# Expert tiles of a routed feed-forward: the gate weights copied to fixed buffers and held still in TensorE, the tokens moving

## The chip, the cores and the metric

One core of a Trainium2 chip runs the whole program as one launch. The metric is the device time of that launch in microseconds, lower is better. The engines are TensorE (PE, with its weight loads shown apart as PEld), VectorE (DVE), ScalarE (ACT), GpSimd (POOL) and SyncE (SP). Each runs its own program; semaphores order them against each other.

## What is computed

The input is 32 sequences of 128 tokens of 128 features, float32. Two layers follow each other, each adding its result to x. The first is a modulated attention and a mixture-of-experts attention with 16 experts. The second makes a conditioned copy of each token (several layer norms scaled by looked-up rows, and a small network) and puts it through a routed feed-forward: 8 experts, each token goes to its two best. The change lies in this last part:

```python
logits = xf @ router_w.T
routing = jax.nn.softmax(logits, axis=-1)
top_w, top_i = lax.top_k(routing, K)             # E = 8, K = 2
top_w = top_w / jnp.sum(top_w, axis=-1, keepdims=True)
...
g = jnp.einsum('nd,ehd->neh', xf, w_gate)        # 128 -> HID = 256
u = jnp.einsum('nd,ehd->neh', xf, w_up)
h = jax.nn.silu(g) * u
y = jnp.einsum('neh,edh->ned', h, w_down)        # 256 -> 128
out = jnp.einsum('ned,ne->nd', y, combine)
```

## The kernel before

**Routed rows.** The 4096 tokens, twice each, are sorted by expert into rows of a DRAM tensor (`sorted`) by POOL's indirect writes. The sorted rows are cut into 71 tiles of 128 rows, numbered t = 0 to 70, and each tile belongs to one expert. Tiles 0 to 24, 25 to 40 and 41 to 70 are mapped to experts in three phases, as the blocks of tokens become routed; DVE works out the map and leaves each tile's expert number in SBUF (`tile_expert`). Within a phase the expert of a tile is known only at run time, so PE reads that number into a register (line 897) and uses it as an index into the weights `w_ff`, which lie in SBUF for all experts: for each, 512 columns of gate and up and 256 of down.

**One tile before the change**, with t the tile whose rows are turned in this step. SP loads its 128 rows (`xs`) four steps earlier.

- PE `tile_turned(t)`: turns xs to features on the partitions (line 595, a helper that all turns share); ACT copies it to `xt`.
- PE `tile_gate(t-1)`: one matmul, xt held still, 512 weight columns moving, into bank 1 or 2 (line 909). Tokens are on the partitions of the result. Then PE loads the next tile's expert number.
- ACT `silu(t-1)` of the gate half into `sg` (line 1972); DVE `hide(t-1)`: sg times the up half into `hp` (line 1599).
- PE `hidden_turned(t-2)`: two turns of hp into bank 6 (line 595); ACT `hidden_copied(t-2)` takes them to `hT` (line 1978).
- PE `tile_down(t-3)`: two matmuls of hT with the down weights into bank 4 (line 929); ACT `result(t-3)` scales them by the routing weight into `res` (line 1984).
- POOL `spread_results(t-4)`: an indirect write of res to the rows named in `dest` (line 2126). DVE `tile_dest(t)` makes dest (line 1591).

After the tiles, SP loads the two results of each token back (`parts`) and DVE adds them to x (`add_result`, line 1607, two additions a block of 512 tokens), and SP stores the output. Blocks 0 to 5 are loaded and added from step 214 on, two steps apart, while the last tiles still run; blocks 6 and 7 come at the end.

**What sets the order.** Every engine runs one loop over steps g = -40 to 229 and does the stages due at g in the order in which they are written; there is no scheduler. Tile t is turned at step 150 + t. The second layer's conditioning and routing of the 8 blocks start at steps 102 to 160, so its last blocks run in the same steps as tiles 0 to 33. On DVE the helper `weave` puts a few instructions of the norms or of the routing behind each instruction of a tile's stage. Waits are on semaphores that count a stage's finished tiles; a wait stops the engine's whole program.

Of the kernel before, what the change touches and what calls it, by code (L numbers as in the profile page):

```python
# [10 lines left out]
ALU = mybir.AluOpType  # L11
# [107 lines left out]
def col(j):  # L119
    return slice(j * P, (j + 1) * P)  # L120
# [35 lines left out]
GATHER, CLEARS = (2, 3, 5, 6), 30  # L156

TILES_AT = 150
LOAD_A = TILES_AT + UPTO[2] + REST + 5
ADD_A, ADD_B = LOAD_A + 4, TILES_AT + MTILES + 4  # L160
FIRST, END = XS, TILES_AT + MTILES + 8
# [7 lines left out]
def build(nc, ins, out, ctx):  # L169
# [27 lines left out]
    def several(n, where, layer, name, shape, dt=F32):  # L197
        return [at(where, layer, f"{name}{k}", shape, dt) for k in range(n)]
# [160 lines left out]
    xs = several(XS_RING, R, 1, "xs", [P, ROW])  # L359
    xt = several(2, R, 1, "xt", [P, P])  # L360
    sg = several(2, R, 1, "sg", [P, HID])
    hp = several(2, R, 1, "hp", [P, HID])
    hT = several(2, R, 1, "hT", [P, HID])
    res = several(RES_RING, R, 1, "res", [P, P])
    dest = at(R, 1, "dest", [P, MTILES], U32)
# [95 lines left out]
    xs_copied = signal("xs_copied", "t")  # L461
    gated = signal("gated", "t")
    silued, hidden = signal("silued", "t"), signal("hidden", "t")
    h_turned, h_copied = signal("h_turned", "t"), signal("h_copied", "t")
    downed = signal("downed", "t")
    weighed = signal("weighed", "t")
    dest_made = signal("dest_made", "t")
# [123 lines left out]
    def _(e):  # L591
# [308 lines left out]
        def tile_gate(t):  # L900
            w.wait_ge(ff_loaded, 16 * E1)
            if t in UPTO:
                load_expert(t)
            w.wait_ge(*xs_copied.at(t, "t"))
            if t > 1:
                w.wait_ge(*hidden.at(t - 2, "t"))
            elif t == 1:
                w.wait_ge(*out_act.at(NBLK - 1, "e55"))
            e.matmul(bank[1 + t % 2], xt[t % 2], w_ff[:, expert_of[t], 0:2 * HID], start=True, stop=True).then_inc(  # L909
                *gated.up(t, "t"))  # L910
            if t + 1 not in UPTO:
                load_expert(t + 1)

        def hidden_turned(t):
            w.wait_ge(*hidden.at(t, "t"))
            if t > 0:
                w.wait_ge(*h_copied.at(t - 1, "t"))
            for i in range(2):
                ins_ = turn(bank[6][:, col(i)], hp[t % 2][:, col(i)])
            ins_.then_inc(*h_turned.up(t, "t"))  # L920

        def tile_down(t):
            w.wait_ge(*h_copied.at(t, "t"))
            if t > 0:
                w.wait_ge(*weighed.at(t - 1, "t"))
            else:
                w.wait_ge(*out_act.at(NBLK - 1, "e63"))
            for i in range(2):
                ins_ = e.matmul(bank[4][:, 0:P], hT[t % 2][:, col(i)], w_ff[:, expert_of[t], col(4 + i)], start=i == 0,
                                stop=i == 1)  # L930
            ins_.then_inc(*downed.up(t, "t"))

        setup()
        for g in range(FIRST, END):
            out_block, out_step = block_at(g, PROJ_OUT, 16)
            if g % 16 == 0 and out_block >= 0:
                project_out(out_block, out_step)
            if 0 <= g < NZ0:
                project_hi(g)
            due(g, KEYS, keys)  # L940
            due(g, TURNED, keys_turned)
            due(g, O_TURNED, values_turned)
            due(g, OUTS, outs)
            due(g, LOGITS, logits)
            due(g, WT, weights_turned)
            due(g, SCORES, scores)
            due(g, PT, p_turned)
            due(g, VT, v_turned)
            due(g, PV, values)
            if g % 16 and out_block >= 0:  # L950
                project_out(out_block, out_step)
            if 0 <= g < NZ0:
                project_lo(g)
            if g == MLP:
                cond_first()
            if g == MLP + 1:
                cond_second()
            if g == MLP + 3:
                cond_turned()
            if g == MLP + 4:  # L960
                cond_base()
            if g == MLP + 6:
                cond_bias()
            t = tile_at(g, 0)
            if t >= 0:
                tile_turned(t)
            t = tile_at(g, 1)
            if t >= 0:
                tile_gate(t)
            t = tile_at(g, 2)  # L970
            if t >= 0:
                hidden_turned(t)
            t = tile_at(g, 3)
            if t >= 0:
                tile_down(t)
            cond_due(g, H2, second)
            cond_due(g, YT, y_turned)
            cond_due(g, ROWS, rows_turned)
            cond_due(g, ROUTER, router)
            cond_due(g, RANK, rank)  # L980
            cond_due(g, F1, turned_1)
            cond_due(g, F2, turned_2)
            cond_due(g, TAB, lambda b: table(b, 2))
            cond_due(g, TAB + 1, lambda b: table(b, 1))
            cond_due(g, F0, turned_0)
            cond_due(g, TAB0, lambda b: table(b, 0))
            mix_due(g)

    @block.vector
    def _(e):  # L990
# [598 lines left out]
        def tile_dest(t):  # L1589
# [2 lines left out]
                *dest_made.up(t, "t"))  # L1592
            yield True

        def hide(t):
            w.wait_ge(*silued.at(t, "t"))
            if t > 1:
                w.wait_ge(*h_turned.at(t - 2, "t"))
            e.tensor_tensor(hp[t % 2], sg[t % 2], bank[1 + t % 2][:, HID:2 * HID], ALU.mult).then_inc(  # L1599
                *hidden.up(t, "t"))  # L1600
            yield True

# [11 lines left out]
        for g in range(FIRST, END):  # L1614
# [46 lines left out]
                g, STATS1, norm_x)  # L1661
            choice, placing = cond_due(g, CHOOSE, choose), cond_due(g, PLACE, place)
            weave(tile_due(g, 0, tile_dest), (norm_3, 2), (norm_1, 2))
            weave(tile_due(g, 1, hide), (norm_3, 5), (norm_1, 5), (norm_2, 5), (choice, 6), (placing, 2))
            for phase, last in enumerate(LAST_BLOCKS):
                if g == COND_AT[last] + MAP:
# [12 lines left out]
    def _(e):  # L1679
# [291 lines left out]
                w.wait_ge(*hidden.at(t - 2, "t"))  # L1971
            e.activation(sg[t % 2], bank[1 + t % 2][:, 0:HID], ACT.Silu).then_inc(*silued.up(t, "t"))  # L1972

        def hidden_copied(t):
            w.wait_ge(*h_turned.at(t, "t"))
            if t > 1:
                w.wait_ge(*downed.at(t - 2, "t"))
            e.activation(hT[t % 2], bank[6][:, 0:HID], ACT.Copy).then_inc(*h_copied.up(t, "t"))

        def result(t):  # L1980
            w.wait_ge(*downed.at(t, "t"))
            if t >= RES_RING:
                w.wait_ge(res_written[t % RES_RING], 16 * (t // RES_RING))
            e.activation(res[t % RES_RING], bank[4][:, 0:P], ACT.Copy, bias=0.0,  # L1984
                         scale=xs[t % XS_RING][:, P + 1:P + 2]).then_inc(*weighed.up(t, "t"))

        setup()
# [1 line left out]
        for g in range(FIRST, END):  # L1989
            due(g, QT, attention_in)  # L1990
            if 0 <= g + 2 < NZ0:
                round_z(g + 2)
            due(g, O_TURNED, outs_scaled)
            due(g, OUTS, outs_out)
            due(g, SQUARE, square)
            due(g, GATE_EXP, route_exp)
            due(g, W_TOK, weights_out)
            due(g, WT, weights_copied)
            due(g, SOFT, soft)
            due(g, PT, p_copied)  # L2000
            due(g, VT, v_copied)
            due(g, PV, values_hi)
            due(g, XS, inputs_scaled)
            due(g, KEYS, keys_out)
            due(g, TURNED, keys_copied)
            for c in weights_due(g):
                weight(c)
            due(g, X0, x0_copied)
            if g == EARLY:
                mirror_early()  # L2010
            if g == EARLY + 1:
                exponents_early()
            due(g, MIRROR, mirror_due)
            due(g, EXP, exponents)
            b, k = block_at(g, PROJ_OUT, 16)
            if b >= 0:
                weigh_out(b, k)
            if g == AW:
                cond_weights()
            if g == MLP + 1:  # L2020
                cond_hidden()
            if g == MLP + 4:
                cond_copied()
            t = tile_at(g, 0)
            if t >= 0:
                tile_copied(t)
            t = tile_at(g, 1)
            if t >= 0:
                silu(t)
            t = tile_at(g, 2)  # L2030
            if t >= 0:
                hidden_copied(t)
            t = tile_at(g, 3)
            if t >= 0:
                result(t)
            cond_due(g, RANK, choice_tanh)
            cond_due(g, Z3, normalised_out)
            cond_due(g, Z2, normalised_pn)
            cond_due(g, Z1, normalised_x)
            cond_due(g, YT, y_out)  # L2040
            cond_due(g, F1, features_1)
            cond_due(g, F2, features_2)
            cond_due(g, F0, features_0)
            cond_due(g, MIX, mlp_in)
            cond_due(g, COPIES, rows_copied)

    @block.gpsimd
    def _(e):
# [81 lines left out]
        for g in range(FIRST, END):  # L2130
# [14 lines left out]
                gather(TILES * b + GATHER.index(k))  # L2145
            if g == MLP:
                tables_zeroed()
            t = tile_at(g, 4)
            if t >= 0:
                spread_results(t)  # L2150
            cond_due(g, CHOOSE, rows)
# [221 lines left out]
```

## Time and profile before

| | |
|---|---|
| median of 3 runs | 789.4 us (787.71 to 790.32) |
| profiled execution, its own time | 789.33 us |
| its span, first to last instruction | 787.5 us |
| mean granted clock of PE | 0.971 of full speed |
| PE busy | 656.4 us (83%) |
| DVE busy | 618.7 us (79%) |
| ACT busy | 539.5 us (69%) |
| POOL busy | 509.3 us (65%) |

The expert tiles lie in the last quarter of the span: the first gate matmul starts at 615.2 us, the last at 769.8. Busy shares of the whole span say little about them, as other stages fill the first 600 us. A line of the page gives a group of like instructions, its busy time and the mean of one; a timeline gives merged instructions in order, and what the engine waited for in brackets. Float32 matmuls show as several records each; a record's duration includes the pipeline's fill, so the distance from start to start is what one costs in a row.

### The profile page before, as it was taken

To read this page: it belongs to the slowest core of one execution; us is meant where nothing else is said; L and a number is where in the kernel's file an instruction comes from. 1 tells how busy PE (TensorE), PEld (TensorE's weight loads), DVE (VectorE), ACT (ScalarE), POOL (GpSimd) and SP (SyncE) were. 2 spreads that over 40 slices of the span, in tenths; PEclk is the share of its full clock that TensorE was granted. 3 is DMA by queue.
4 is the path that set the end of the run, shared out by engine and by line. 5 is a ranking of instruction groups with operands and counts; after the bars stand their busy time and mean duration, and the time that the engine had idled before them with its cause. 6 is when DMAs were issued, how large, how long until landed. Compare 5 with 4: busy or idle time off the path is not lost.

```text
span 787.5 us, 12280 instructions
## 1 busy us (share of the span) xinstructions
PE 656.4 (83%) x3092; PEld 488.2 (62%) x3092; DVE 618.7 (79%) x1776; ACT 539.5 (69%) x1531; POOL 509.3 (65%) x464
## 2 busy tenths in 40 slices
PE   2132787999999999999799999997776987989992
PEld 1020665877878778778578767775454665656661
DVE  2998988889999999999979976977679778462344
ACT  4454444677988888888468778767777677656771
POOL 3887799797796996977845334554223166677653
PEclk9999999999999999999889999999979899999996
DMA  7601586756557656576267665216012132233366
GB/s 225 226 1 55 138 183 146 181 157 143 160 135 167 135 138 166 141 138 164 79 137 195 153 142 158 81 48 228 28 45 74 45 99 61 71 85 89 89 208 200
DMA packets 91780, 100.60 MB, mean 128 GB/s; under 512 B 8496, under 2 KB 67152, under 8 KB 91584
## 3 DMA queue, kind: packets, MB, share of 16 engines
q1 hardware_dynamic: 85856, 86.71, 43.0%
q0 software_dynamic: 5856, 13.12, 5.1%
q8 instruction: 26, 0.43, 0.2%
q14 instruction: 42, 0.34, 0.2%
HBM read 66.36 MB, written 33.44 MB: 127 GB/s over the span
## 4 chain that ended last, share of the span: by engine, by line
PE 33%; DVE 25%; POOL 19%; issue 11%; ACT 11%; DMA 1%; SPq 0%; POOLq 0%; DVEq 0%; ACTq 0%
POOL av_l L2063 10%; POOL zl_l L2069 5%; PE bank L668 4%; PE bank L669 4%; PE bank L675 4%; PE bank L595 3%; PE bank L909 3%; ACT terms L1867 3%; POOL planes L2126 3%; DVE sc_l L1052 2%; DVE z_l L1206 2%; DVE osum_l L1093 2%; PE bank L727 2%; PE bank L729 2%; PE bank L728 2%
## 5 line engine op out<-in xcount | busy, mean ns | idle before, releaser
L2069 POOL TENSOR_TENSOR zl_l<-z_l,zh_l 128x512 fp32r<-128x512 f32 x128 | 165.0, 1292 | 100.2 <-ACT zh_l L1817 95.7
L1867 ACT ACTIVATE terms<-bank,w_out_l 128x128 f32<-128x128 f32 x512 | 165.0, 507 | 48.8 <-PE bank L729 47.2
L2063 POOL TENSOR_TENSOR av_l<-sc_l,kd_l 128x512 f32<-128x512 f32 x126 | 151.3, 1224 | 18.4 <-ACT sc_l L1759 11.1
L668 PE MATMUL bank<-zh_l,wqkvhi_l 128*128 128x512 f32 x384 | 156.8, 408 | 7.2 <-ACT zh_l L1817 5.8
L669 PE MATMUL bank<-zh_l,wqkvlo_l 128*128 128x512 f32 x384 | 154.1, 401 | 0.0
L675 PE MATMUL bank<-zl_l,wqkvhi_l 128*128 128x512 f32 x384 | 114.4, 406 | 9.8 <-POOL zl_l L2069 9.6
L2126 POOL DMA_INDIRECT planes<-res_l,dest_l x71 | 70.1, 988 | 65.7 <-ACT res_l L1984 39.5
L1817 ACT ACTIVATE zh_l<-z_l 128x512 fp32r<-128x512 f32 x128 | 85.3, 667 | 33.3 <-DVE z_l L1206 24.9
L1206 DVE TENSOR_TENSOR z_l<-bank,w_all_l 128x512 f32<-128x512 f32 x128 | 87.0, 681 | 6.9 <-POOL zl_l L2069 4.3
L668 PEld LDWEIGHTS bank<-zh_l,wqkvhi_l 128*128 128x128 f32 x384 | 73.7, 192 | 27.7 <-issue 10.6
L675 PEld LDWEIGHTS bank<-zl_l,wqkvhi_l 128*128 128x128 f32 x384 | 70.6, 190 | 32.6 <-POOL zl_l L2069 17.0
L1093 DVE TENSOR_REDUCE osum_l<-av_l 128x32 f32<-128x512 f32 x128 | 82.4, 677 | 9.6 <-POOL av_l L2063 9.4
L669 PEld LDWEIGHTS bank<-zh_l,wqkvlo_l 128*128 128x128 f32 x384 | 73.9, 193 | 16.1 <-issue 0.7
L1599 DVE TENSOR_TENSOR hp_l<-sg_l,bank 128x256 f32<-128x256 f32 x71 | 29.7, 419 | 62.3 <-ACT sg_l L1972 57.0
L909 PE MATMUL bank<-w_ff_l,xt_l 128*128 x142 | 73.8, 602 | 0.0
L727 PE MATMUL bank<-wohi_l,oh_l 128*128 128x512 f32 x128 | 64.4, 503 | 6.9 <-ACT terms L1867 6.7
L1245 DVE TENSOR_REDUCE x<-terms 128x128 f32<-128x1152 f32 x32 | 43.0, 1345 | 15.6 <-ACT terms L1867 15.6
L729 PE MATMUL bank<-wohi_l,ol_l 128*128 128x512 f32 x128 | 51.8, 405 | 0.0
L728 PE MATMUL bank<-wolo_l,oh_l 128*128 128x512 f32 x128 | 51.7, 404 | 0.0
L2109 POOL DMA_INDIRECT sorted<-yx,pos_l x32 | 31.3, 979 | 29.7 <-DVE yx L1457 20.8
L2109 POOL DMA_INDIRECT sorted<-yx_l,pos_l x32 | 31.4, 980 | 29.3 <-DVE yx_l L1457 20.5
L595 PEld LDWEIGHTS bank<-const,hp_l 128*128 128x128 f32 x142 | 19.4, 142 | 49.1 <-DVE hp_l L1599 27.4
(302 smaller groups left out, 1445.0 us busy)
## 6 DMA issues: line engine op xcount, KB each, us to landing
w_all_l<-w_rows SPq DMA_DIRECT2D x128, 256.0 KB, 3.6
sorted<-zero_row SPq DMA_DIRECT2D x30, 585.0 KB, 7.4
xs_l<-sorted SPq DMA_DIRECT2D x71, 65.0 KB
pw_rows<-pw_row_l SPq DMA_DIRECT2D x32, 128.0 KB, 2.6
pw_l<-pw_rows SPq DMA_DIRECT2D x8, 512.0 KB, 4.0
parts_l<-planes SPq DMA_DIRECT2D x8, 512.0 KB, 4.6
w_ff_l<-in_w_ff SPq DMA_DIRECT2D x8, 384.0 KB, 6.5
xT_l<-in_xT SPq DMA_DIRECT2D x8, 256.0 KB, 3.8
```

Source lines behind the costliest of these rows:

```text
L668: e.matmul(bank[i], wqkv[0][:, k, i, :], zh[n % RING], start=k == 0, stop=False)
L669: e.matmul(bank[i], wqkv[1][:, k, i, :], zh[n % RING], start=False, stop=False)
L675: ins_ = e.matmul(bank[i], wqkv[0][:, k, i, :], zl[n % RING], start=False, stop=k == E0 - 1)
L727: e.matmul(ob, hi, wo[0][:, es, :], start=True, stop=False)
L909: e.matmul(bank[1 + t % 2], xt[t % 2], w_ff[:, expert_of[t], 0:2 * HID], start=True, stop=True).then_inc(*gated.up(t, "t"))
L1093: e.tensor_reduce(osum[:, j, HD * h0:HD * (h0 + QH)].rearrange("p (h d) -> p h d", d=HD), av[n % 4].rearrange("p (h d s) -> p h d s", s=HE ...
L1206: e.tensor_tensor(z[n % 3], bank[3], w_all[n % W_RING], ALU.mult).then_inc(*z_made.up(n, "z"))
L1817: e.activation(zh[n % RING], z[n % 3], ACT.Copy).then_inc(*z_rounded.up(n, "z"))
L1867: e.activation(terms[four // 2][:, :, n % 8], ob[:, col(i)], ACT.Copy, bias=0.0, scale=w_out[b % 2][:, j, n:n + 1]).then_inc(*out_act.up(b ...
L2063: e.tensor_tensor(dst, p, v, ALU.mult).then_inc(*av_made.up(av_count(b, n)[0], "av"))
L2069: e.tensor_tensor(zl[n % RING], z[n % 3], zh[n % RING].bitcast(F32), ALU.subtract).then_inc(*z_split.up(n, "z"))
L2126: e.indirect_dma_start(planes, bass.IndirectOffsetOnAxis(ap=dest[:, t:t + 1], axis=0), res[t % RES_RING], None).then_inc(res_written[t % R ...
```

## The change

DVE gets a new stage, `fetch(t)`, in step 150 + t behind `tile_dest(t)` and ahead of `hide(t-1)`. It copies the expert's 512 columns of gate and up weights from `w_ff` into one of two fixed buffers `wg` (which take the place of hp), as a reduction over an axis of one, indexed by a register, and then loads the next tile's expert number into that register. `tile_gate` waits for the fetch and does four matmuls of 128 columns: a block of wg held still, the tile's tokens (xt) moving. The result has inner units on the partitions and tokens in the columns, two blocks for gate and two for up. So `hide` writes hT directly; `hidden_turned` and `hidden_copied` are gone. `tile_down` moves up one step (`DOWN = 2`), with it `result` and POOL's write, and writes bank 6 in place of bank 4.

```diff
+DOWN = 2
...
-    hp = several(2, R, 1, "hp", [P, HID])
+    wg = several(2, R, 1, "wg", [P, 2 * HID])
...
             w.wait_ge(*xs_copied.at(t, "t"))
+            w.wait_ge(*fetched.at(t, "t"))
             if t > 1:
                 w.wait_ge(*hidden.at(t - 2, "t"))
...
-            e.matmul(bank[1 + t % 2], xt[t % 2], w_ff[:, expert_of[t], 0:2 * HID], start=True, stop=True).then_inc(
-                *gated.up(t, "t"))
+            for i in range(4):
+                ins_ = e.matmul(bank[1 + t % 2][:, col(i)], wg[t % 2][:, col(i)], xt[t % 2], start=True, stop=True)
+            ins_.then_inc(*gated.up(t, "t"))
...
-        def hidden_turned(t):
+        def tile_down(t):
             w.wait_ge(*hidden.at(t, "t"))
-            if t > 0:
-                w.wait_ge(*h_copied.at(t - 1, "t"))
-            for i in range(2):
-                ins_ = turn(bank[6][:, col(i)], hp[t % 2][:, col(i)])
-            ins_.then_inc(*h_turned.up(t, "t"))
...
+        def load_fetched(t):
+            phase, n = phase_of(t)
+            w.wait_ge(*maps[phase].at(0, "e"))
+            k = e.value_load(tile_expert[phase][0:1, n:n + 1], min_val=0, max_val=E1 - 1)
+            fetched_of[t] = bass.DynSlice(k, 1)
+
+        def fetch(t):
+            w.wait_ge(ff_loaded, 16 * E1)
+            if t in UPTO:
+                load_fetched(t)
+            if t > 1:
+                w.wait_ge(*gated.at(t - 2, "t"))
+            e.tensor_reduce(wg[t % 2], w_ff[:, fetched_of[t], 0:2 * HID].rearrange("p a c -> p (a c)").unsqueeze(2),
+                            AX, ALU.add).then_inc(*fetched.up(t, "t"))
+            if t + 1 not in UPTO:
+                load_fetched(t + 1)
+            yield True
+
         def hide(t):
             w.wait_ge(*silued.at(t, "t"))
             if t > 1:
-                w.wait_ge(*h_turned.at(t - 2, "t"))
-            e.tensor_tensor(hp[t % 2], sg[t % 2], bank[1 + t % 2][:, HID:2 * HID], ALU.mult).then_inc(
+                w.wait_ge(*downed.at(t - 2, "t"))
+            e.tensor_tensor(hT[t % 2], sg[t % 2], bank[1 + t % 2][:, HID:2 * HID], ALU.mult).then_inc(
...
             weave(tile_due(g, 0, tile_dest), (norm_3, 2), (norm_1, 2))
+            weave(tile_due(g, 0, fetch), (norm_3, 2), (norm_1, 2))
             weave(tile_due(g, 1, hide), (norm_3, 5), (norm_1, 5), (norm_2, 5), (choice, 6), (placing, 2))
```

Three places in the engines' programs show what stands in a row. Names end in the number of a buffer; ISA is a register instruction of the sequencer. The first is DVE at tile 2's first step, among the norms (stats, mean_var, rstd) and the routing (before, places) of two blocks. Before:

```order
L1406 TENSOR_TENSOR fT_l_158<-fT_l_158,bank 128x512 [waits feat_pe,feat_act]
L1591 TENSOR_TENSOR dest_l_232<-xs_l_196,p_l_141 128x1 [waits xs_loaded2]
L1325 BN_STATS stats_l_150<-x 128x6 [waits norm_act]
L1325 BN_STATS stats_l_150<-x 128x6
L1599 TENSOR_TENSOR hp_l_209<-sg_l_207,bank 128x256 [waits silued]
L1325 BN_STATS stats_l_150<-x 128x6 x2
L1329 BN_AGGR mean_var_l_152<-stats_l_150 128x2 [waits norm_dve]
```

And now; the lines of the changed file differ by a few:

```order
L1398 TENSOR_TENSOR fT_l_158<-fT_l_158,bank 128x512 [waits feat_pe,feat_act]
L1583 TENSOR_TENSOR dest_l_232<-xs_l_196,p_l_141 128x1 [waits xs_loaded2]
L1317 BN_STATS stats_l_150<-x 128x6 [waits norm_act]
L1317 BN_STATS stats_l_150<-x 128x6
L1601 ISA [waits gated]
L1601 TENSOR_REDUCE wg_l_208<-w_ff_l_127 128x512
L1592 TENSOR_LOAD tile_expert_l_191
L1592 ISA x2
L1317 BN_STATS stats_l_150<-x 128x6 x2
L1611 TENSOR_TENSOR hT_l_211<-sg_l_207,bank 128x256 [waits silued]
L1321 BN_AGGR mean_var_l_152<-stats_l_150 128x2 [waits norm_dve]
```

The copy and the register load stand between tile_dest and the hide of the tile before; two instructions of the norm, woven behind the fetch, have come ahead of that hide as well.

The second is DVE in the last tiles, where a block's results (parts) are added to x. Before:

```order
L1599 TENSOR_TENSOR hp_l_209<-sg_l_207,bank 128x256 [waits h_turned,silued]
L1607 TENSOR_TENSOR x<-x,parts_l_235 128x512 [waits parts_loaded0]
L1607 TENSOR_TENSOR x<-x,parts_l_235 128x512 [waits x_added]
L1591 TENSOR_TENSOR dest_l_232<-xs_l_199,p_l_141 128x1 [waits xs_loaded5,x_added]
L1599 TENSOR_TENSOR hp_l_208<-sg_l_206,bank 128x256 [waits h_turned,silued]
```

And now:

```order
L1611 TENSOR_TENSOR hT_l_211<-sg_l_207,bank 128x256 [waits downed,silued]
L1619 TENSOR_TENSOR x<-x,parts_l_235 128x512 [waits parts_loaded0]
L1619 TENSOR_TENSOR x<-x,parts_l_235 128x512 [waits x_added]
L1583 TENSOR_TENSOR dest_l_232<-xs_l_199,p_l_141 128x1 [waits xs_loaded5,x_added]
L1601 ISA [waits gated]
L1601 TENSOR_REDUCE wg_l_209<-w_ff_l_127 128x512
L1592 TENSOR_LOAD tile_expert_l_193
L1592 ISA x2
L1611 TENSOR_TENSOR hT_l_210<-sg_l_206,bank 128x256 [waits downed,silued]
```

Every step has a copy and a register load more, ahead of its hide; the additions stand where they stood.

The third is PE in the steady run of the last tiles. Before, a step and the next one's down:

```order
L595 MATMUL bank<-const,xs_l_202 128x128 [waits xs_copied,xs_loaded8]
L909 ISA
L909 MATMUL bank<-w_ff_l_127,xt_l_205 128x512
L897 TENSOR_LOAD tile_expert_l_193
L897 ISA x2
L595 MATMUL bank<-const,hp_l_208 128x128 [waits h_copied,hidden]
L595 MATMUL bank<-const,hp_l_208 128x128
L929 ISA [waits weighed]
L929 MATMUL bank<-w_ff_l_127,hT_l_211 128x128
L929 ISA
```

And now:

```order
L596 MATMUL bank<-const,xs_l_200 128x128 [waits xs_copied,xs_loaded6]
L912 MATMUL bank<-xt_l_205,wg_l_209 128x128 [waits fetched]
L912 MATMUL bank<-xt_l_205,wg_l_209 128x128 x3
L898 TENSOR_LOAD tile_expert_l_193
L898 ISA x2
L924 ISA [waits weighed,hidden]
L924 MATMUL bank<-w_ff_l_127,hT_l_210 128x128
L924 ISA
L924 MATMUL bank<-w_ff_l_127,hT_l_210 128x128
```

The two turns of hp are gone from between the gate and the down matmuls, the gate is four matmuls with wg held still and waits for the fetch, and the register load on PE remains, as the down weights are still indexed.

## Rows read from the trace of the kernel before

**Rows 1.** By stretch: us, busy and (x) of PE PEld DVE ACT POOL, PEclk, DMA, GB/s

```profile
610.00:636.40 26.40, 24.30 (x116) 16.14 (x115) 19.72 (x100) 18.54 (x58) 7.68 (x8) 0.90 0.26 71
636.40:661.80 25.40, 22.72 (x127) 15.58 (x126) 18.47 (x102) 18.53 (x55) 15.91 (x17) 1.00 0.26 72
...
707.00:735.00 28.00, 28.00 (x146) 18.86 (x146) 7.40 (x31) 19.22 (x65) 21.26 (x23) 0.94 0.31 89
```

**Rows 2.** Who waited for whom, 615 to 690: us in total, times, longest

```profile
DVE hp_l L1599 <- ACT sg_l L1972: 17.6, 14, 3.0
...
PE bank L595 <- DVE hp_l L1599: 6.2, 5, 1.9
```

**Rows 3.** Chain of waits in order of time, 610 to 707: start, us, what

```profile
625.39 0.15 DVE dest_l L1591
...
638.61 0.22 PE bank L595 x2
...
705.79 0.16 DVE dest_l L1591
...
706.34 0.44 PE bank L595 x2
```

**Rows 4.** PE in order of time, 727.8 to 729.8: start, us, instruction, x records

```profile
727.81 0.38 PE L595 MATMUL bank<-const,hp_l 128*128 128x128 f32 x2
728.02 0.61 PE L929 MATMUL bank<-w_ff_l,hT_l 128*128 x4
728.47 0.27 PE L595 MATMUL bank<-const,xs_l 128*128 128x128 f32 x1
728.58 1.02 PE L909 MATMUL bank<-w_ff_l,xt_l 128*128 x2
729.44 0.38 PE L595 MATMUL bank<-const,hp_l 128*128 128x128 f32 x2
```

**Rows 5.** The page's groups, one line: busy us, mean ns of one, idle before

```profile
L1093 DVE TENSOR_REDUCE osum_l<-av_l 128x32 f32<-128x512 f32 x128 | 82.4, 677 | 9.6 <-POOL av_l L2063 9.4
```

**Rows 6.** Chain of waits at 370 and at 624: start, us, what

```profile
370.55 1.18 DVE osum_l L1093 x2
...
624.41 0.02 DVEq L81
```

**Rows 7.** Line 897 in 728.2 to 729: ns min/median/max, first and last start

```profile
L897 PEldq TENSOR_LOAD <-tile_expert_l x1: 297/297/297, 728.0 to 728.0; - x1
L897 PEldq FUSED_REGOPS  x1: 151/151/151, 728.4 to 728.4; - x1
L897 PEldq SEQ_ASSERT  x1: 18/18/18, 728.6 to 728.6; - x1
```

**Rows 8.** DVE in order of time, near 624 and from 759: start, us, instruction

```profile
624.12 1.35 DVE L1245 TENSOR_REDUCE x<-terms 128x128 f32<-128x1152 f32 x1
...
759.49 0.42 DVE L1599 TENSOR_TENSOR hp_l<-sg_l,bank 128x256 f32<-128x256 f32 x1 [1.15 <-ACT sg_l L1972]
759.83 1.41 DVE L1607 TENSOR_TENSOR x<-x,parts_l 128x512 f32<-128x512 f32 x2
...
771.09 0.42 DVE L1599 TENSOR_TENSOR hp_l<-sg_l,bank 128x256 f32<-128x256 f32 x1
```

**Rows 9.** ACT in order of time, the last result; in brackets the idle time

```profile
773.84 0.37 ACT L1984 ACTIVATE res_l<-bank,xs_l 128x128 f32<-128x128 f32 x1 [0.99 <-PE bank L929]
```

**Rows 10.** POOL in order of time: start, us, instruction, [idle before <-releaser]

```profile
624.42 0.98 POOL L2126 DMA_INDIRECT planes<-res_l,dest_l  x1 [25.86 <-ACT res_l L1984]
...
727.22 0.96 POOL L2126 DMA_INDIRECT planes<-res_l,dest_l  x1 [0.30 <-issue]
...
772.20 1.47 POOL L2126 DMA_INDIRECT planes<-res_l,dest_l  x1 [0.31 <-issue]
...
775.75 0.95 POOL L2126 DMA_INDIRECT planes<-res_l,dest_l  x1 [0.30 <-issue]
```

**Rows 11.** Line 909, its weight loads: ns min/median/max, first and last start

```profile
L909 PEld LDWEIGHTS bank<-w_ff_l,xt_l x142: 186/192/337, 615.1 to 769.3; 128*128 128x128 f32 x142
```

## What the change will do to the time: the prediction

> **What bounds the kernel now.** The change touches only the expert tiles of the second layer, which run from 615 us to the end, so I read that stretch alone. First the table by stage [rows 1]. From 610 to 707 no engine is full: PE is busy for 22.72 us of 25.40, DVE for 18.47, ACT for 18.53. The tiles run there between the norms, the routing and the last attention blocks. From 707 on PE is busy for all of its 28.00 us, and DVE only for 7.40. So there are two regimes, and the same edit has opposite signs in them: the change gives DVE work and takes work from PE.
>
> Next, who waits in the first regime [rows 2]: DVE stands in front of the hide for 17.6 us in 14 pauses (room for more DVE work), and PE waits for the hide in 5 places, 6.2 us (no room there). The chain of waits [rows 3] shows which of the two counts: between 610 and 707 it passes through DVE's tile_dest 7 times (first 625.39, last 705.79) and through PE's two turns of hp 13 times (first 638.61, last 706.34). The fetch is put right behind tile_dest.
>
> For the second regime, PE in order of time [rows 4]: a step is 1.63 us from turn to turn (727.81 to 729.44). The starts split it into hp's turns 0.21, down 0.45, the turn of xs 0.11 and the gate 0.86. DVE between the last tiles [rows 8]: the hide of tile 70, the last, starts at 771.09, that of tile 63 at 759.49, so these seven steps take 11.60, with four additions (1.44 to the next instruction) between them. ACT and POOL close the chain [rows 9, 10].
>
> **The price of a fetch on DVE.** The copy is a reduction over an axis of one, from 128x512 float32 in SBUF. The nearest row reduces the same 128x512 input [rows 5]: 677 ns of one, and 1.18 us for two in the chain, 0.59 each [rows 6]. It writes 32 columns where the copy writes 512; the input is what it streams, so I take 0.59. The register load does not run on DVE's datapath. On PE the same three instructions take 0.30, 0.15 and 0.02 us and start over 0.6 us [rows 7], so about 0.70 until the next can go. On DVE the sequencer was at work at 624.41 while a reduction that started at 624.12 ran for 1.35 us [rows 6, 8], so the load should run under the copy. Then the next instruction comes at 0.70, the longer of the two. Bounds: 0.59, where the sequencer comes free sooner, and 0.80, where the copy is a little longer or does not start at once. I take 0.70, since it is the row of the same instructions. Nobody but the hide is queued behind the fetch. Its wait on gated(t-2) is long satisfied: PE runs one tile behind.
>
> **Stretch 610 to 707 (tiles 0 to 33): +4.6.** 34 fetches of 0.70 are 23.8 us of new DVE work; the 14 pauses can take back 17.6, which leaves 6.2. The old chain gives a floor: 7 fetches on it, less 13 pairs of turns at 0.19 net (below): 4.9 - 2.5 = +2.4. Carried from tile to tile (0.70 added ahead of each hide, each pause giving back at most its length, and only where what ends it is not itself late) I get 2.6 at the fifth hide, 5.4 near 669, 3.5 at 699 and 4.9 at 705.79, less 0.3 for the turns at 706.34, where PE is slow (0.44 for two). So +4.6; with 0.59 a fetch it is +3.0, with 0.80 +6.7. The woven fetch also brings up to four norm instructions ahead of a hide. They are moved, not added; at nothing, since the chain follows the norm itself there.
>
> **Tail, tiles 34 to 63: -5.5.** PE loses two turns, 0.21 to 0.22 a step. The gate becomes four matmuls of 128 columns, each with its own weights. Down is the row for that: two such matmuls stand as four records in 0.45, 0.112 each, every one with its own weight load [rows 4]. Eight are 0.894 against 0.86, so +0.03. Net -0.19, and the step becomes 1.44. DVE fits under it: dest 0.08, fetch 0.70, hide 0.34 are 1.12. From tile 34 to 63 there are 29 steps: -5.5. ACT loses a copy a tile; it isn't the bound, so nothing.
>
> The Trainium skill, "TensorE: Matmul & The Clock Gate", section Back-to-back issue gap, puts a stream of weight load and 128-column matmul at about 81 ns each, not the 56 that the columns alone give. Taking a float32 matmul as four passes, an estimate by that page makes the gate 16 x 81 ns = 1.30 us, the step 1.85 and the tail slower by about 6 us. The row of down (0.112 for what would be two passes) stands against it; what would follow is the rival on weight loads.
>
> **Last seven tiles: +1.2.** Here the four additions share DVE with seven hides and six fetches: 4 x 1.44 + 7 x 0.34 + 6 x (0.08 + 0.70) = 12.82 against 11.60. PE no longer sets the pace there, so the turns give nothing.
>
> **After the last hide: -1.6 and -0.8.** From the hide of tile 70 (771.09) to its result on ACT (773.84) pass 2.75 us: turn, copy, down [rows 8, 9]. Without turn and copy it is hide 0.42, down 0.45 and hand-overs, about 1.15: -1.6. From the result to its indirect write (775.75) pass 1.91 [rows 10], because POOL's two issues before it, beside DVE's additions, took 1.47. With the results further apart I take 1.12, the delay of the steady tail: -0.8. POOL itself is near full in the tail (0.96 plus 0.30 of issue, 1.26 a tile, under the new 1.44). The landing, the last additions and the store come behind this and are unchanged.
>
> **Sum**, against the profiled run's 789.33 (span 787.5; the median of the three runs is 789.4, so no correction): 789.33 + 4.6 - 5.5 + 1.2 - 1.6 - 0.8 = 787.2. With 0.59 a fetch: 789.33 + 3.0 - 5.5 + 0.6 - 2.4 = 785.0. With 0.80: 789.33 + 6.7 - 5.5 + 1.8 - 2.4 = 789.9. About 0.3% (787.0 and 791.8) is what a measurement can tell from no change, and the forecast lies just inside it.
>
> **Rivals.**
> *The register load is not hidden on DVE.* If the load waits for the copy, or the hide for both in turn, a fetch costs 0.59 + 0.70 = 1.29. Stretch: 34 x 1.29 = 43.9 less 17.6 of pauses is 26 at most; carried from tile to tile +18. Tail: DVE's step is 0.08 + 1.29 + 0.34 = 1.71, over 1.63, +2.3. Last seven: +4.7. End -2.4. Together 812, slower. It decides from a fetch of some 0.87 on, where the terms cancel to more than 0.3%. For it: no row shows a load from SBUF into a DVE register. Against it: 624.41 [rows 6, 8], and PE's own load at 728.0, issued while PE still ran down (728.02), ahead of the gate at 728.58 [rows 4, 7].
> *The weight loads show.* If wg's loads are not under the matmuls, eight records cost what a load takes; the gate row of 0.86 has two. The gate's loads now take 0.19 each [rows 11]; with that for each of eight the gate is 1.54 and the step 2.1, so 29 steps are 13.5 longer, the last seven 3.1 (14.7 against 11.6): 789.33 + 4.6 + 13.5 + 3.1 - 2.4 = 808, slower. Against it: down's records stand 0.112 apart with a load each [rows 4], and it decides from some 0.13 each.
> *The copies slow POOL.* Two issues beside DVE's additions took 1.47 for 0.96 [rows 10]. Half of that a tile (+0.25) makes POOL's pitch 1.51, above PE's new 1.44, and the last write some 8 us later: about 796. Against it: the issue at 624.42 took 0.98 under the reduction that ran from 624.12 [rows 8, 10].
> The Trainium skill, "SBUF — State Buffer", section SBUF: two separate sides, warns that a float32 tensor copy from SBUF to SBUF on VectorE locks GpSimd out of writing DMA descriptors until it ends; by it a plain copy would give this rival, or worse. Its section Who interferes with whom excepts tensor_reduce on trn2, and the 0.98 agrees.
> *The pauses hide it all.* If DVE's new work meets only pauses, the floor of the chain holds (+2.4) and a fetch is 0.59: 784 to 785, faster.
>
> **How the numbers follow.** Forecast case with its bounds (785.0 to 789.9, the last rival within it): 0.77. It is split by the price of a fetch: below 787.0 with 0.37, within 0.3% 0.38, above 0.02. Register load in series 0.12, weight loads 0.06, POOL 0.05: all slower. So faster 0.37, same 0.38, slower 0.25. The range runs from 784 to 797: it holds the forecast's case and POOL's and leaves out the two that are dearer, 0.18.
>
> **What would show it.** A fetch of 0.59 whose hide starts 0.70 after it; PE's step at 1.44 in the tail with no pause; the cold restart near 707 later by 4 to 5 us; seven last steps of 12.8 paced by DVE; the last result 1.15 after its hide. Wrong if a pause stands between fetch and hide, if the gate's records are further apart than 0.112, or if POOL's issues stretch beside the copies.

## The result, and the profile after

The changed kernel takes 792.75 us (median of 18 runs, 788.74 to 795.53), the kernel before 790.32 on the same chips (18 runs, 786.57 to 791.63). The ratio is 1.004, 95% interval 1.0026 to 1.0054: slower by 0.4%, where 787.2 and a small gain was forecast.

The profiled execution of the changed kernel took 788.74 us (span 786.9), the shortest of the 18, so its total can't be set against the other profile's 787.5. Its tiles can. The table measures from the start of tile 0's hide, with a second execution of either kernel beside the first (both are experiments below). The hides are line 1599 before and line 1611 after; all numbers are distances between their starts, and the last to the span's end.

| us | tiles 0 to 34 | 34 to 63 | 63 to 70 | 70 to the end | sum |
|---|---|---|---|---|---|
| before, two executions | 94.94, 94.72 | 47.54, 47.54 | 11.60, 11.59 | 16.41, 16.04 | 170.49, 169.90 |
| changed, two executions | 101.04, 101.11 | 42.52, 42.39 | 14.54, 14.54 | 14.29, 14.28 | 172.39, 172.32 |
| difference of the means | +6.2 | -5.1 | +2.9 | -1.9 | +2.2 |
| forecast | +4.6 | -5.5 | +1.2 | -2.4 | -2.1 |

The changed kernel's first execution has these hides (DVE in order of time; tiles 0, 34, 63 and 70):

```profile
614.51 0.42 DVE L1611 TENSOR_TENSOR hT_l<-sg_l,bank 128x256 f32<-128x256 f32 x1 [1.43 <-ACT sg_l L1985]
...
715.55 0.42 DVE L1611 TENSOR_TENSOR hT_l<-sg_l,bank 128x256 f32<-128x256 f32 x1 [0.67 <-PE bank L924]
...
758.07 0.42 DVE L1611 TENSOR_TENSOR hT_l<-sg_l,bank 128x256 f32<-128x256 f32 x1 [0.36 <-PE bank L924]
...
772.61 0.42 DVE L1611 TENSOR_TENSOR hT_l<-sg_l,bank 128x256 f32<-128x256 f32 x1
```

In these executions the pieces repeat within 0.4 us, and their sum, +2.2, is about what the medians differ by (+2.4). The signs of all four are as forecast; two of the losses were sized too small.

The stages by time, against [rows 1] (columns as there; the clock is the last column but two):

```profile
610.00:636.40 26.40, 22.03 (x140) 18.02 (x139) 22.33 (x104) 16.07 (x50) 8.83 (x9) 0.91 0.26 73
636.40:661.80 25.40, 21.95 (x163) 18.74 (x162) 21.42 (x104) 16.67 (x48) 15.03 (x17) 1.00 0.26 69
...
707.00:735.00 28.00, 25.50 (x210) 25.20 (x211) 19.76 (x56) 14.22 (x47) 21.08 (x22) 0.94 0.31 89
```

DVE's busy time went from 18.47 to 21.42 us in the middle line and PE's from 22.72 to 21.95; in the tail DVE has 19.76 where it had 7.40. Who waited, 615 to 690, against [rows 2]:

```profile
PE bank L912 <- DVE wg_l L1601: 11.5, 6, 2.7
...
DVE hT_l L1611 <- PE bank L924: 4.7, 5, 1.5
...
DVE hT_l L1611 <- ACT sg_l L1985: 2.5, 4, 0.8
```

DVE's 17.6 us in front of the hide have shrunk to 2.5 and 4.7. The waits of 6.2 us that PE had for the hide are gone as such; it now waits 11.5 us for wg. PE in the steady tail, against [rows 4]:

```profile
741.96 0.27 PE L596 MATMUL bank<-const,xs_l 128*128 128x128 f32 x1
742.07 1.06 PE L912 MATMUL bank<-xt_l,wg_l 128*128 128x128 f32 x8
742.96 0.61 PE L924 MATMUL bank<-w_ff_l,hT_l 128*128 x4
743.41 0.27 PE L596 MATMUL bank<-const,xs_l 128*128 128x128 f32 x1
```

The step is 1.45 us (741.96 to 743.41): turn 0.11, gate 0.89, down 0.45. The chain through two of the last seven steps, of which [rows 8] shows the start and the end before (start, us, what; pieces of 0.02 to 0.05 between them are hand-overs):

```profile
762.32 0.42 DVE hT_l L1611
762.74 0.61 DVE x L1619
...
763.38 0.70 DVE x L1619
...
764.10 0.07 DVE dest_l L1583
...
764.22 0.70 DVE wg_l L1601
...
764.97 1.17 PE bank L912 x8
...
766.16 0.39 ACT sg_l L1985
...
766.58 0.42 DVE hT_l L1611
```

From one hide behind which an addition stands to the next such hide the chain does not stay on DVE: addition, dest, copy, then **gate on PE and silu on ACT**, and only then the hide. The hide of the tile between runs on DVE beside the gate (764.95) and is off the chain. And the end, the last result on ACT and the last indirect write on POOL, against [rows 9, 10]:

```profile
773.93 0.37 ACT L1991 ACTIVATE res_l<-bank,xs_l 128x128 f32<-128x128 f32 x1 [1.07 <-PE bank L924]
```

```profile
775.05 0.96 POOL L2130 DMA_INDIRECT planes<-res_l,dest_l  x1 [0.38 <-issue]
```

The result now starts 1.32 us after the hide of tile 70 (772.61), where it was 2.75.

### The profile page after: what moved, and what is told of

It is laid out like the page before. It is cut to its first block, busy times and chain, and to the rows that moved or that the text cites. A ratio compares the mean times of both kernels' runs of the same rounds, so it can differ in the third digit from the quotient of the medians.

```text
span 786.9 us, 13061 instructions
## 1 busy us (share of the span) xinstructions
PE 646.1 (82%) x3376; PEld 515.0 (65%) x3376; DVE 658.7 (84%) x1847; ACT 519.0 (66%) x1460; POOL 507.8 (65%) x464
## 4 chain that ended last, share of the span: by engine, by line
PE 40%; DVE 22%; POOL 17%; ACT 10%; issue 8%; DMA 2%; DVEq 1%; SPq 0%; POOLq 0%; ACTq 0%
POOL av_l L2067 10%; PE bank L912 6%; POOL zl_l L2073 5%; PE bank L669 5%; PE bank L676 4%; PE bank L670 4%; PE bank L596 3%; ACT terms L1880 3%; PE bank L924 3%; DVE sc_l L1044 2%; PE bank L728 2%; PE bank L730 2%; PE bank L729 2%; DVE osum_l L1085 2%; DVE prod_l L1038 1%
## 5 line engine op out<-in xcount | busy, mean ns | idle before, releaser
L912 PE MATMUL bank<-xt_l,wg_l 128*128 128x128 f32 x568 | 78.0, 281 | 19.4 <-DVE wg_l L1601 19.4
L912 PEld LDWEIGHTS bank<-xt_l,wg_l 128*128 128x128 f32 x568 | 70.7, 196 | 26.0 <-DVE wg_l L1601 22.8
L1985 ACT ACTIVATE sg_l<-bank 128x256 f32<-128x256 f32 x71 | 27.3, 385 | 44.8 <-PE bank L912 44.4
L1611 DVE TENSOR_TENSOR hT_l<-sg_l,bank 128x256 f32<-128x256 f32 x71 | 29.8, 419 | 25.6 <-PE bank L924 16.1
```

Of the source, the lines that this page charges most:

```text
L912: ins_ = e.matmul(bank[1 + t % 2][:, col(i)], wg[t % 2][:, col(i)], xt[t % 2], start=True, stop=True)
```

## The experiments

Times are medians; ratios are against the kernel before on the same chip, with their 95% intervals. The pieces are those of the table above. "A" is the theory that the gate's new wait for the copy makes the loss, "B" that DVE's added work does, and "C", formed after the second round, that PE's clock has a share.

### The two kernels again (after_again, before_again; no edit)

> The changed kernel itself, for a second profiled execution beside its 18 times (median 792.75). Theory A (the gate's new wait: PE's gate stands behind a copy that DVE issues behind its other work) and theory B (the copies' and register loads' own time on DVE, wherever the wait stands) both expect 792 to 794, ratio 1.003 to 1.005. The first execution began the tiles 2.5 us earlier than the kernel before (hide of tile 0 at 614.51 against 617.01). If that was chance, this one begins them nearer to 617 and ends 1 to 3 us later than 786.9; the distances from tile 0 on repeat: +6 over tiles 0 to 34, 1.45 a step up to tile 63, 14.5 for the last seven.

> The kernel before itself, as a control and for a second profiled execution. Every theory expects ratio 1.000, 788 to 791. What it tells: in the first execution of the changed kernel's rerun PE fell to half clock at 543 to 549 and everything behind came 2.5 us later, while the kernel before and the first execution of the changed one did not fall there. If that is chance, this execution may show such a fall too, and the distances from the hide of tile 0 on repeat (94.9 to tile 34, 47.5 to tile 63, 11.6 to tile 70, 16.4 to the end) within 0.5.

Measured: the changed kernel 791.86 us, ratio 1.0043 (1.0028 to 1.0058), the kernel before 1.0011 (0.9995 to 1.0026), which is no difference. The pieces are in the table. Tile 0 began at 617.18 and 615.00. PE's granted clock differs with it, ahead of the tiles, in code that the change does not touch (in the kernel before it is 0.66 from 582 to 592 in the first execution and 0.83 in the second). The stretch 541 to 550, the changed kernel's second execution and then its first:

```profile
541.00:550.00 9.00, 8.32 (x30) 6.08 (x31) 6.13 (x23) 5.41 (x16) 3.97 (x5) 0.62 0.93 354
```

```profile
541.00:550.00 9.00, 7.16 (x37) 4.67 (x35) 7.98 (x25) 7.32 (x23) 3.57 (x5) 1.00 0.88 334
```

Clock 0.62 against 1.00; what runs behind came 2.6 us later, where at 436 it had been 0.5 us later. Of these four executions one had this fall (0.50 from 543 to 549). So whole spans of single executions scatter by more than the effect, and in these four the pieces behind tile 0 do not.

### The copy alone on the old kernel (copy_only)

```diff
+            weave(tile_due(g, 0, fetch), (norm_3, 2), (norm_1, 2))
             weave(tile_due(g, 1, hide), ...
```

Nothing uses the copy; PE's program is that of before.

> The kernel before with the fetch added on DVE and nothing using it: PE still turns, gates and downs as before and waits for no copy. Theory B: the full price of the DVE work, +5 to +7 over tiles 0 to 34, little in the tail, +1 to +2 in the last seven: 796 to 799. Theory A: without the gate's wait the work mostly falls into DVE's pauses (20.2 us in 17 in front of the hide), +2 to +3: 792 to 793.

Measured: 795.69 us, 1.0072 (1.0052 to 1.0091). Pieces 98.03, 47.51, 12.79, 16.19: +3.2, 0, +1.2. In the timed median it looks like B, in the pieces (+4.3 from tile 0 on) it is between the two; the other 3 us lie ahead of tile 0 (619.79). They came in with falls of PE's clock that the first execution of the kernel before did not have: 0.66 in 87 to 92, 135 to 140 and 442 to 447 and 0.57 in 545 to 549, against 1.00 in all four there. The last seven are telling, from the hide of tile 63 to that of 70:

```profile
765.32 0.42 DVE L1621 TENSOR_TENSOR hp_l<-sg_l,bank 128x256 f32<-128x256 f32 x1 [0.55 <-ACT sg_l L1995]
...
778.11 0.42 DVE L1621 TENSOR_TENSOR hp_l<-sg_l,bank 128x256 f32<-128x256 f32 x1
```

12.79 is the forecast's sum of DVE work there (12.82), and here PE waits for no copy. With the wait, and the same six copies, they take 14.54.

### No copy at all (no_copy_fixed)

```diff
-            weave(tile_due(g, 0, fetch), (norm_3, 2), (norm_1, 2))
...
-            w.wait_ge(*fetched.at(t, "t"))
...
-  wg[t % 2][:, col(i)], xt[t % 2], ...
+  w_ff[:, 0, col(i)], xt[t % 2], ...
```

> The changed kernel without any fetch: the four gate matmuls hold expert 0's weights still, straight from w_ff, for every tile, so that part of the result is not the right expert's. It shows what PE's part of the change is worth alone. Theory B (DVE's added work is the whole loss): tiles 0 to 34 at 92 to 94 against 94.9, 1.45 a step in the tail (-5.4), the last seven at 10.3 to 11.6, the end -2.1: 779 to 782. Rival (the new direction of the gate itself costs in the first stretch, by weight loads or clock): tiles 0 to 34 still at 97 or more, 785 to 788.

Measured: 779.83 us, 0.9906 (0.9881 to 0.9932). Pieces 92.87, 42.46, 10.73, 15.63. PE's part of the change is worth 8.5 us from tile 0 on (161.70 against 170.2); what DVE does for it costs 10.7. The rival in which the gate's new direction itself is dear falls. The end, 15.63, was expected at some 14.3.

### The copy without the register load (no_load)

```diff
-  w_ff[:, fetched_of[t], 0:2 * HID].rearrange("p a c -> p (a c)").unsqueeze(2)
+  w_ff[:, 0, 0:2 * HID].unsqueeze(2)
```

> The changed kernel without the register load on DVE: the copy takes expert 0's weights each time, so that part of the result is left out. Theory A: a fetch goes from about 0.70 to 0.59, worth 1 to 2 us on the chain: 790.5 to 792. Theory B with the load as the culprit: the instructions of the load stand 0.5 us apart in the chain at some ten places between 615 and 705, so 786 to 788.

Measured: 791.36 us, 1.0032 (1.0012 to 1.0052); pieces 98.69, 42.47, 14.40, 14.29. The median moved little, as A had it, and the culprit of B, a load in series with the copy, is out: where nothing else holds it, the next instruction follows the copy after 0.60 us without the load and after 0.59 to 0.73 with it. The first piece is 2.4 shorter, more than 0.1 a tile on the chain should give; one fall of the clock fewer is part of that (below).

### The copy two tiles earlier, behind the hide (early)

```diff
-            weave(tile_due(g, 0, fetch), (norm_3, 2), (norm_1, 2))
             weave(tile_due(g, 1, hide), (norm_3, 5), (norm_1, 5), (norm_2, 5), (choice, 6), (placing, 2))
+            finish(tile_due(g, -2, fetch))
```

Four buffers in place of two.

> The copy moved: DVE fetches two tiles ahead, behind the hide, into four buffers; all work is as in the changed kernel. Theory A: PE's waits for wg (16.6 us in 9 between 610 and 710) go to under 3, the last seven steps fall from 14.5 to about 12.8, tiles 0 to 34 cost 2 to 4 less: 787 to 789, ratio to before 0.996 to 0.998. Theory B: same work in the same order of magnitude ahead of the hides, 792 to 793.

Measured: 793.46 us, 1.006 (1.0044 to 1.0075). Pieces 101.26, 42.77, 12.04, 15.18. A is right in the last seven and wrong in the first stretch. Of the 2.5 us that the last seven gained some 0.6 is a copy less, five in place of six, as the copies now run two tiles ahead; the rest is the order. In the first stretch the waits for wg went, but PE waited for hides instead (line 924, the down matmuls; who waited for whom, 612 to 719):

```profile
PE bank L924 <- DVE hT_l L1611: 13.1, 7, 2.9
```

So between tiles 0 and 34 the place of the copy did not help: PE then stands for the hide that the copies delay. In the last seven the order decides; DVE's rows of this run show no pause between two additions:

```profile
764.81 1.41 DVE L1619 TENSOR_TENSOR x<-x,parts_l 128x512 f32<-128x512 f32 x2
766.26 0.16 DVE L1583 TENSOR_TENSOR dest_l<-xs_l,p_l 128x1 uint32<-128x1 f32 x1
766.34 0.42 DVE L1611 TENSOR_TENSOR hT_l<-sg_l,bank 128x256 f32<-128x256 f32 x1
766.68 0.68 DVE L1601 TENSOR_REDUCE wg_l<-w_ff_l 128x512 f32 x1
767.27 0.15 DVE L1583 TENSOR_TENSOR dest_l<-xs_l,p_l 128x1 uint32<-128x1 f32 x1
767.34 0.42 DVE L1611 TENSOR_TENSOR hT_l<-sg_l,bank 128x256 f32<-128x256 f32 x1
767.67 0.68 DVE L1601 TENSOR_REDUCE wg_l<-w_ff_l 128x512 f32 x1
768.27 1.41 DVE L1619 TENSOR_TENSOR x<-x,parts_l 128x512 f32<-128x512 f32 x2
```

### A plain copy in place of the reduction (plain_copy)

```diff
-            e.tensor_reduce(wg[t % 2], ....unsqueeze(2), AX, ALU.add)
+            e.tensor_copy(wg[t % 2], ...)
```

> The changed kernel with a plain tensor copy in place of the reduction. If the copy's form decides: a copy of 128x512 float32 could be shorter than the reduction's 0.68 (0.35 to 0.45), which takes 3 us or more from tiles 0 to 34, 788 to 790; by the skill's rule it would then hold up POOL's indirect writes beside it, issues of 0.96 growing by up to the copy's length, which in the tail (1.26 a tile against PE's 1.45) does not reach the end. If the register load is the longer part of a fetch (0.70), nothing changes: 791 to 793.

Measured: 789.72 us, 1.0021 (0.9998 to 1.0044), not to be told from no change, nor, the two intervals overlapping, from the changed kernel. Pieces 97.95, 42.36, 13.87, 14.73, the first 3.1 shorter than in the changed kernel, with two falls of the clock in place of three (see busy_pe below). The copy takes 0.42 in place of 0.68 us, and POOL's issue beside it 1.15 in place of 0.96 (POOL in order of time, then DVE in the same step):

```profile
742.73 1.14 POOL L2129 DMA_INDIRECT planes<-res_l,dest_l  x1 [0.30 <-DVE dest_l L1583]
```

```profile
742.63 0.42 DVE L1601 COPY wg_l<-w_ff_l 128x512 f32 x1
```

The Trainium skill, "SBUF — State Buffer", section Who interferes with whom, counts plain copies among VectorE's operations that can hold GpSimd off the shared port, and excepts reductions on trn2. Both sides agree with these rows, though the issue grew by 0.19, not by the copy's whole length. In the tail the 1.15 and the 0.30 of issue just fit PE's step of 1.45.

### The weights by DMA in place of the copy (dma_fetch)

```diff
+            k = e.value_load(tile_expert[phase][0:1, n:n + 1], min_val=0, max_val=E1 - 1)
+            e.dma_start(wg[t % 6], ins["w_ff"][:, bass.DynSlice(k, 1), 0:2 * HID]....then_inc(
+                wg_loaded[t % 6], 16)
```

On SP, behind load_tile; DVE's fetch is out.

> The changed kernel with the copy taken from DVE: SP's queue loads each tile's gate weights from DRAM into a ring of six buffers, four tiles ahead, 256 KB a tile. Theory B: like the run without any fetch, 779 to 783. Rival (18 MB more of DMA traffic delays the tiles' rows, the indirect writes or the loading of the results): PE waits for wg or xs in the tail, 785 or more.

Measured: 812.12 us, 1.0314 (1.029 to 1.0338). The first piece is the best of all, 91.31, and the tail the worst: 63.48. There SP's issues are the bound (SP's queue in order of time):

```profile
740.58 0.34 SPq L2221 DMA_DIRECT2D xs_l<-sorted  x1
741.69 0.34 SPq L2231 DMA_DIRECT2D wg_l<-in_w_ff  x1
742.81 0.34 SPq L2221 DMA_DIRECT2D xs_l<-sorted  x1
```

1.11 us an issue, two a tile: 2.2 us where PE needs 1.45. The waits say the same: between 712 and 790 PE stood 20.1 us for xs and not for wg, and SP itself waited 0.8 us in all. So the cause was not the traffic, as the rival had it, but the issuing queue.

### Work for PE in its waits (busy_pe, three executions)

```diff
+            if t in (5, 13, 15, 32):
+                w.wait_ge(*out_act.at(NBLK - 1, "e63"))
+                for _ in range(2):
+                    e.matmul(bank[4], ident, p1[:, 0:512], start=True, stop=True)
             w.wait_ge(*fetched.at(t, "t"))
```

In the changed kernel the granted clock falls three times between tiles 0 and 34, each time when PE comes, or has just come, out of a wait for wg of 2 to 3 us (tile 13's wait, of 2.7, had no fall behind it). The stretches around these falls in its first execution:

```profile
630.00:637.00 7.00, 6.38 (x35) 5.14 (x36) 5.95 (x26) 2.97 (x9) 3.01 (x4) 0.76 0.56 153
664.00:672.00 8.00, 6.08 (x34) 5.55 (x35) 6.40 (x27) 3.46 (x10) 3.02 (x5) 0.79 0.14 41
709.00:714.00 5.00, 4.59 (x26) 4.59 (x27) 2.66 (x8) 1.30 (x4) 3.78 (x5) 0.66 0.18 65
```

What such a fall does stands in the chain of waits there, against [rows 3], where PE's turns of hp stood:

```profile
665.50 0.38 DVE wg_l L1601
...
665.92 1.97 PE bank L912 x8
667.89 0.85 PE bank L924 x4
668.74 0.85 PE bank L596 x4
...
670.57 0.89 PE bank L912 x8
```

The gate that comes out of the wait takes 1.97 us, the next one 0.89.

> The changed kernel with two matmuls of 128x512 more on PE (1.7 us at full clock, into a bank that nobody reads) ahead of the gate of tiles 5, 13, 15 and 32, where PE waits 2.0 to 3.0 us for the copy. Theory C (PE's clock: the longer waits let the granted clock fall to half three times between tiles 0 and 34, against one or two in the kernel before, and each fall costs some 1.7 us behind it): the falls near 632, 666 and 710 go, tiles 0 to 34 take 97 to 98.5 in place of 101.1, total 788 to 790, ratio 0.999 to 1.001. Theory B (DVE's work alone): 101 as before, 792 to 793, or 1 more where a filler does not fit its wait.

> The kernel with fillers on PE again, for a second profiled execution: the first was the fastest of its twelve (785.38 against a median of 790.64), with tile 0 at 613.61 and tiles 0 to 34 in 98.60 without a fall of the clock. Theory C (the falls between tiles 0 and 34 cost some 2.5 us of the change): 98 to 99 again, and a slower execution differs ahead of tile 0. Theory B (DVE's work alone, the first execution being a lucky one): falls or waits are back and the stretch takes 100 or more.

> The same for a third execution, with the same two expectations: 98 to 99 over tiles 0 to 34 by theory C, 100 or more by theory B.

Measured: tiles 0 to 34 in 98.60, 98.71 and 100.58; the other pieces as in the changed kernel, but for an end of 15.3 in the last two. The first two had no fall there, the third one at 689 to 692 (clock 0.50), so with the same program one fall goes with 1.9 us. The first execution by stretches:

```profile
613.60:640.00 26.40, 22.79 (x154) 18.21 (x154) 23.60 (x109) 16.74 (x49) 11.63 (x12) 1.00 0.29 79
640.00:665.00 25.00, 22.13 (x144) 16.99 (x143) 21.72 (x112) 14.48 (x43) 14.78 (x17) 1.00 0.21 65
665.00:690.00 25.00, 22.53 (x178) 20.16 (x178) 19.52 (x86) 14.97 (x44) 15.60 (x17) 1.00 0.22 63
690.00:715.00 25.00, 21.19 (x169) 19.10 (x169) 20.61 (x78) 10.88 (x36) 19.18 (x21) 1.00 0.29 82
```

So C holds for that piece: without falls it costs +3.8, with three +6.2, both against a kernel before that has a fall or two there itself. But for the total C missed: the timed median, 790.64, is 1.0038 (1.0021 to 1.0055), hardly better than the changed kernel's. The last two executions had the fall at 542 ahead of the tiles, the first hadn't. What the clock costs in an average execution stays open.

### The weights by DMA first, by DVE later (dma_then_dve)

```diff
+BY_DMA = 34
...
+                if t < BY_DMA:
+                    load_gate(t)
...
+            if tile_at(g, -2) >= BY_DMA:
+                finish(fetch(tile_at(g, -2)))
```

> The gate weights of tiles 0 to 33 come by SP's queue from DRAM, where DVE is short of time; from tile 34 on DVE copies them two tiles ahead behind the hide, where it has time. If the loss is DVE's work in the first stretch and the latency from the copy to the hide in the last seven steps, both go: tiles 0 to 34 at 91 to 92 (as with DMA alone), 42.5 in the tail, 12.0 in the last seven (as in the run with the early copy), the end 14.3 to 15.2: 778 to 781, ratio 0.988 to 0.991. If the DMA load itself holds up the rest, 785 or more.

Measured: 780.09 us, 0.9904 (0.9878 to 0.9931): **1% faster than the kernel before**, and faster than the changed one. Pieces 91.55, 42.45, 12.03, 14.80; the first as with DMA alone, the third as with the early copy. In the first stretch DVE is free of the copies, SP has time for the second issue (2.7 us a tile, where two issues take 2.2), and no fall of the clock comes (three stretches from tile 0's hide to tile 34's):

```profile
616.80:650.00 33.20, 29.74 (x216) 25.50 (x217) 27.02 (x152) 21.29 (x65) 17.42 (x19) 1.00 0.61 172
650.00:680.00 30.00, 24.93 (x185) 21.45 (x184) 22.07 (x120) 17.54 (x51) 18.25 (x21) 1.00 0.52 149
680.00:708.30 28.30, 23.30 (x196) 22.22 (x197) 17.04 (x76) 15.71 (x49) 21.73 (x24) 1.00 0.60 172
```

## Why the prediction was wrong

The forecast was a gain of 2.1 us; the pieces show a loss of 2.2. Of the 4.3 us between them the last seven tiles are 1.7, the stretch 1.6, the end 0.5 and the tail 0.4; the first two together turned the sign. That 792.75 lies within the stated 784 to 797 is luck: the range reached above the forecast case for POOL's rival alone, which did not occur, and none of the four rivals made the loss. (The 8 us of POOL's rival do not follow from its pitch either: 0.07 a step over the tail's 29 steps is 2.)

**The price of a fetch: right.** 0.70 was taken; the rows have 0.59 to 0.73. The load runs under the copy, so the first rival falls, and the reduction left POOL's issues at 0.96 in the tail, so the third falls too (a plain copy brings them to 1.15).

**Tail: right, by -5.1 for -5.5.** The step is 1.45 for 1.44, and eight records stand in 0.89 us. The second rival falls. The forecast's estimate from the Trainium skill's 81 ns a matmul ("TensorE: Matmul & The Clock Gate", section Back-to-back issue gap), a gate of 1.30, does not agree with these rows: 0.89.

**Last seven: wrong, +2.9 for +1.2.** The failing step is "Nobody but the hide is queued behind the fetch", and with it the sum of DVE work as the bound. PE's gate waits for the fetch too. An addition that holds up DVE holds up the copy, and then copy, gate, silu and hide follow one after the other: 4.26 us for two tiles (hides at 762.32 and 766.58) where the sum has 3.68. The sum itself was exact for what it counted: 12.79 with the same work and no waiting gate; with the copies ahead, of which five fall into these steps, it would be 12.12, and 12.03 and 12.04 were measured. Shown.

**Stretch: wrong in size, +6.2 for +4.6.** The delay was carried through DVE's pauses with PE at full clock but for the restart near 707. Measured without falls it is +3.8, a little less than forecast; the term that was left out is what PE's longer waits (up to 3.0 us, before 2.1) do to the clock: 2.4 us in these traces. Shown for the trace: two executions of the same program without a fall against one with it; its share in the median isn't. The step that failed in the last seven fails here too, as six times the chain of waits goes from a copy straight to PE's gate, but moving the copy gained nothing (101.26). And the two halves of the change do not add up: the copies cost +3.2 on the old kernel's PE program, and on the new one 5.8 without falls (98.65 against 92.87, which has two falls itself) and 8.2 with three. Why is not shown.

**End: -1.9 for -2.4.** The result came at 1.32, not 1.15. Its write followed 1.12 behind, as forecast; but the 1.91 of before, from which the gain was taken, is of the first execution, and in the second it was 1.40.

**Ahead of the tiles** the forecast had nothing, rightly as to the code. But single spans there differ by 2.5 us with a fall of the clock that comes in some executions, so the forecast's base, one execution of 789.33, was itself uncertain by more than the change that was forecast.

## What to carry to other kernels

When work is moved to an engine that has idle time, list every engine that waits for its result. A copy ahead of a matmul joins the two engines' programs at a new point, and whatever stands ahead of the copy in its engine's order now stands ahead of the matmul. Have such a copy run tiles ahead, behind the instruction that the others wait for (in the last seven tiles the order was worth some 1.8 us, between tiles 0 and 34 nothing), and choose its engine by stretch: here DMA while DVE was full, DVE while SP's queue would have been.

## What the runs showed that I had not expected

PE's granted clock fell to 1.2 GHz (0.50 in 666.2 to 669.4) as PE came out of waits of 2 to 3 us, and it stayed there for 3 to 4 us with PE busy all the time; in the same place of the same program it fell in some executions and not in others (541 to 550: 0.62 and 1.00). The kernel before had one fall between tiles 0 and 34 in its first execution and two in its second, at equal length (94.94 and 94.72): by its fall at 656 the second execution lost 1.3 us against the first, and by 666 it had made that up. A fall need not cost what it delays.
